# The loads of the value and output weights move from the sync queue to GpSimd's queue

## The chip, the cores and the metric

The kernel runs on all eight cores of one Trainium2 chip. A core has five engines with a program each: TensorE (PE, matrix products into PSUM), VectorE (DVE), ScalarE (ACT), GpSimd (POOL) and SyncE (SP, which here only issues DMA transfers). They meet through semaphores. Each engine works through its own program in order, so whatever stands behind a waiting instruction waits too. The metric is the device time of the slowest core, in microseconds; several runs are taken and the median counts.

## What is computed

A batch of 2 rows of 128 tokens with 256 features goes through three layers: cross-attention to 2048 context vectors, a state-space layer, and a mixture of experts. The change lies in the first:

```
x = x + xattn(layernorm(x), ctx)      # 16 heads, 8 key/value heads of 128, softmax over 2048
    q = xn @ Wq;  k = ctx @ Wk;  v = ctx @ Wv     (each k, v serves a pair of heads)
    out = softmax(q k^T / sqrt(128)) v;  y = out @ Wo
x = x + ssm(layernorm(x));  x = x + moe(layernorm(x))
```

All is float32. Eight cores share the tokens: a core has one batch row's context, a window of tokens and all the weights.

## The kernel before

The attention is done pair by pair (pairs 0 to 7, heads 2i and 2i+1, called the even and the odd head). Wk is folded into q, so a head's scores are products with the context itself, and the probabilities are multiplied with the context (`context sums`, into `pv_ps`) before Wv and Wo are applied. To keep float32 accuracy, operands are split into a high and a low part (`_hi`, `_lo`), and a product is three matmuls.

For one head, in order: TensorE makes four banks of scores; VectorE takes them with the mask into `probs` (line 1263) and finds the maximum `nmax` (1268); ScalarE makes the exponentials (1007). For pairs 2 to 6 the probabilities are then turned by DMA. ScalarE writes the high half-planes in 16 bits (`planes`, line 998), VectorE the low ones (1282), and SP transposes each into `pt16` (348): high and low of the first half, then of the second, four per head, eight per pair. There is one buffer of planes, so a half-plane of the next head may be written only when that of the head before has landed. TensorE's context sums of pair s (607 to 609) start two heads later and wait for the first half of both heads' planes (`plane_in`).

When the sums of a pair are done, ScalarE takes `outT` and `outT_hi` (1015, 1022), GpSimd makes `outT_lo` (405, `low_outT`), TensorE multiplies with the value weights (`project_v`) and later with the output weights (`project_out`), ScalarE takes `y_new` (1038), and GpSimd adds it to `yacc` (412, `add_y`).

The value and output weights of pair i, 320 KB, come into one buffer, `wvo_sb`. GpSimd splits them into `wvo_hi` and `wvo_lo` (399 and 401, `split_wvo`), of which there are two buffers. The next load may start when the split has read `wvo_sb`. GpSimd's program for iteration i is: `low_outT(i-2)`, `add_y(i-3)`, `split_wvo(i-1)`.

The order of each queue is written out by hand. SP's is, from the planes on:

```
for n in DMA_UNITS:                     # heads 4 to 13
    for half in range(2):
        for z in range(2):
            turn_plane(n, half, z)
    i, h = divmod(n, 2)
    if h == 0:
        load_wvo(i)
    elif h == 1 and i + 3 <= LAST:
        load_wqk(i + 3)
```

Of the kernel before, what the change touches and what calls it, by code (L numbers as in the profile page):

```python
# [69 lines left out]
def cross_attention_ssm_moe(nc, x, live_row, ctx, ctx_t, mask, wqk, wvo, wv_t, win_t, small_by_row, small_by_head, wout_t, w1, w2, out):  # L70
    with ExitStack() as stack:
        def sem(name):
            return stack.enter_context(nc.semaphore(name))
# [60 lines left out]
        wvo_sb = a_sb("wvo_sb", [P, WVO])  # L134
# [97 lines left out]
        ctx_in, wvo_in = sem("ctx_in"), sem("wvo_in")  # L232
# [13 lines left out]
        wvo_high, wvo_split = sem("wvo_high"), sem("wvo_split")  # L246
# [1 line left out]
        xnT_ps, xnT_ok, x1_ok, ahead_exp = (sem(n) for n in ("xnT_ps", "xnT_ok", "x1_ok", "ahead_exp"))  # L248

        q_ps, q_ok, qk_ps, qkhi_ok, qk_ok = (sem(n) for n in ("q_ps", "q_ok", "qk_ps", "qkhi_ok", "qk_ok"))  # L250
        wo_in = sem("wo_in")
        wv_in, wvo_fold_ps, wvo_fold_ok = sem("wv_in"), sem("wvo_fold_ps"), sem("wvo_fold_ok")
        fold_ps, fold_ok = sem("fold_ps"), [sem(f"fold_ok{h}") for h in range(2)]
        scores, masked, negmax, exps, any_ok = (sem(n) for n in ("scores", "masked", "negmax", "exps", "any_ok"))
# [24 lines left out]
        LAST = NKV - 1  # L279
# [15 lines left out]
        def half_of(half):  # L295
            return slice(half * HALF, (half + 1) * HALF)
# [18 lines left out]
        @block.sync  # L315
        def _(sp):
            sp.dma_start(x_sb[:], x).then_inc(x_in, 16)
            for j in range(NB):
                cols = slice(j * BANK, (j + 1) * BANK)
                sp.dma_start(ctxT_raw[:, cols], ctx_t[:, cols]).then_inc(ctxT_in[j], 16)  # L320
            sp.dma_start(wqk_sb[:, 1], wqk[1]).then_inc(wqk_in[1], 16)
            sp.dma_start(ctx_raw[:], ctx.rearrange("(n p) v -> p n v", p=P)).then_inc(ctx_in, 16)
            sp.dma_start(wvo_sb[:], wvo[0]).then_inc(wvo_in, 16)
            sp.wait_ge(qk_ps, 1)
            sp.dma_start(wqk_sb[:, 0], wqk[2]).then_inc(wqk_in[0], 16)
            sp.dma_start(wv_last[:], wv_t).then_inc(wv_in, 16)
            sp.dma_start(by_row[:], small_by_row).then_inc(vec_in, 16)
            sp.dma_start(by_head[:].rearrange("p k h -> p (k h)"), small_by_head.partition_broadcast(P)).then_inc(vec_in, 16)
            sp.dma_start(live_cols[:], live_row.partition_broadcast(P)).then_inc(vec_in, 16)
            sp.dma_start(wout[:], wout_t.rearrange("(j p) n -> p j n", p=P)).then_inc(wout_in, 16)  # L330
            sp.dma_start(win[:], win_t.rearrange("(k p) n -> p k n", p=P)).then_inc(win_in, 16)
            sp.dma_start(w1_sb[:], w1.rearrange("(k p) g h -> p k g h", p=P)).then_inc(w1_in, 16)

            def load_wqk(i):
                sp.wait_ge(qk_ps, i - 1)
                sp.dma_start(wqk_sb[:, i % 2], wqk[i]).then_inc(wqk_in[i % 2], 16)

            def load_wvo(i):
                sp.wait_ge(wvo_split, i)
                sp.dma_start(wvo_sb[:], wvo[i]).then_inc(wvo_in, 16)  # L340

            def turn_plane(n, half, z):
                i, h = divmod(n, 2)
                sp.wait_ge((plane_hi, plane_lo)[z], 2 * (n - 2 * FIRST) + half + 1)
                if h == 0 and half == 0 and z == 0:
                    sp.wait_ge(pv, 1 if i < FIRST + 2 else i - 1)
                cs = slice(half * ST // 2, (half + 1) * ST // 2)
                sp.dma_start_transpose(pt16[:, i % 2, cs, z, h], planes[:, z, half_of(half)]).then_inc(plane_in[half][z], 16)

            load_wvo(1)  # L350
            load_wqk(3)
            load_wqk(4)
            for z in range(2):
                sp.wait_ge(ctx16_lo, 2 * z + 2)
                sp.dma_start_transpose(c16[:, z], planes[:, z]).then_inc(c16_in[z], 16)
            for n in DMA_UNITS:
                for half in range(2):
                    for z in range(2):
                        turn_plane(n, half, z)
                i, h = divmod(n, 2)  # L360
                if h == 0:
                    load_wvo(i)
                elif h == 1 and i + 3 <= LAST:
                    load_wqk(i + 3)
            sp.wait_ge(qk_ps, LAST)
            sp.dma_start(wqk_sb[:, (LAST - 1) % 2, 0:2 * D], wvo[LAST][:, P:]).then_inc(wo_in, 16)

            sp.wait_ge(pv, LAST)
            sp.dma_start(w2_sb[:], w2).then_inc(w2_in, 16)
            sp.wait_ge(res_ok, 1)  # L370
            sp.dma_start(out.rearrange("t (q c) -> q t c", q=PARTS), res[:]).then_inc(out_sent, 16)
            sp.wait_ge(out_sent, 16)

        @block.gpsimd
        def _(pool):
# [17 lines left out]

            def split_wvo(i):

                pool.wait_ge(wvo_in, 16 * i + 16)
                if i >= 2:
                    pool.wait_ge(y_ps, i - 1)
                pool.tensor_tensor(wvo_hi[:, i % 2], wvo_sb[:], zero[:].broadcast_to([P, WVO]), ALU.add).then_inc(wvo_high, 1)  # L399
                pool.wait_ge(wvo_high, i + 1)  # L400
                pool.tensor_tensor(wvo_lo[:, i % 2], wvo_sb[:], wvo_hi[:, i % 2].bitcast(F32), ALU.subtract).then_inc(wvo_split, 1)  # L401

            def low_outT(s):
                pool.wait_ge(outThi_ok, s + 1)
                pool.tensor_tensor(outT_lo[:], outT[:], outT_hi[:].bitcast(F32), ALU.subtract).then_inc(outT_ok, 1)  # L405
# [35 lines left out]
            for i in range(NKV):  # L441
                if 2 <= i:
                    low_outT(i - 2)
                if 3 <= i:
                    add_y(i - 3)
                if i == 2:
                    split_wvo(1)
                    pool.wait_ge(wout_in, 16)
                    for j in range(NJ):
                        pool.tensor_scalar(wout[:, j], wout[:, j], normw[:, j:j + 1], 1.0, ALU.mult, ALU.mult).then_inc(wout_ok, 1)  # L450
                if i == 1:
                    split_wvo(0)
                    scale_ctx()
                    low_ctx16()

                    pool.wait_ge(vec_in, 48)
                    pool.tensor_tensor(skip[:], dskip.unsqueeze(2).broadcast_to([P, NH, OWN]),
                                       picks[:, CW:].unsqueeze(1).broadcast_to([P, NH, OWN]), ALU.mult).then_inc(skip_ok, 1)
                if 3 <= i:
                    split_wvo(i - 1)  # L460
# [778 lines left out]
        def _(dve):  # L1239
# [241 lines left out]

            v = misc_ps[:, 0:NH]
            _, pos, posl, _, e, lnu, um, lost, over_u, rest = (dtv[:, k] for k in range(10))
            dve.wait_ge(dt_abs, 1)
            nc.vector.tensor_scalar(pos, v, 0.0, None, ALU.max).then_inc(pos_ok, 1)
# [145 lines left out]
```

## Time and profile before

| | us |
|---|---|
| median of 3 runs | 175.18 (174.72 to 181.64) |
| the profiled execution | 174.14 |
| its span, core 3, the slowest | 172.3 |
| spans of all cores | 170.3 to 172.3 |
| TensorE busy, core 3 | 157.1 (91%) |
| VectorE, ScalarE, GpSimd busy | 115.0 (67%), 107.1 (62%), 66.8 (39%) |

The span is from the first to the last instruction of a core; the device time has some work around it. Busy times are sums over the span. An engine's idle time is charged to the semaphore that came last. DMA issues are not counted as busy; their durations are those of the issue, and a transfer lands later.

### The profile page before, as it was taken

Reading aid. Unit: us, or ns where it says so; the run is one execution under the profiler, and the core shown is the slowest. Engines: PE = TensorE matmul, PEld = TensorE weight load, DVE = VectorE, ACT = ScalarE, POOL = GpSimd, SP = SyncE. Lnnn points to the kernel's source line nnn. Section 1 sums busy time; section 2 is a strip of 40 time slices with the busy share of each in tenths; the row PEclk is TensorE's granted clock in tenths of the full one; section 3 lists DMA queues with packets and bytes.
Section 4 is the critical chain, followed back from the end, with each engine's and each line's share of the span. In section 5 each row is a group of like instructions: output and inputs, shape, how many; then the busy total and the mean of one; then the engine's idle time right before and its main releaser. Section 6 shows DMA issues by size and latency. Waiting matters only on the chain.

```text
span 172.3 us, 3163 instructions; the slowest of 8 cores (170.3 to 172.3 us)
## 1 busy us (share of the span) xinstructions
PE 157.1 (91%) x1116; PEld 125.9 (73%) x1116; DVE 115.0 (67%) x364; ACT 107.1 (62%) x174; POOL 66.8 (39%) x78
## 2 busy tenths in 40 slices
PE   5999999989999999599989986895999998999991
PEld 5867888958888768477867855573899897986550
DVE  0599997578597988558879766696242555754641
ACT  2376899763976875667389746946374720775620
POOL 2104992899000078009205900961091351141000
PEclk9999999999999999969999999999699999999999
DMA  5897899999089996999899779919605960000000
GB/s 134 223 309 200 270 308 315 332 221 165 20 160 175 229 209 116 222 178 211 134 202 220 116 177 195 177 27 242 134 2 177 344 211 4 0 0 4 0 4 8
DMA packets 51924, 27.47 MB, mean 159 GB/s; under 512 B 47172, under 2 KB 48196, under 8 KB 51524
## 3 DMA queue, kind: packets, MB, share of 16 engines
q1 hardware_dynamic: 51732, 26.94, 71.6%
q10 hardware_dynamic: 176, 0.33, 0.6%
q8 instruction: 9, 0.15, 0.4%
q14 instruction: 7, 0.06, 0.1%
HBM read 15.69 MB, written 0.03 MB: 91 GB/s over the span
## 4 chain that ended last, share of the span: by engine, by line
PE 33%; issue 28%; POOL 23%; DVE 5%; ACT 4%; DMA 4%; SPq 1%; POOLq 0%; DVEq 0%
POOL wvo_lo L401 6%; POOL yacc L412 5%; POOL wvo_hi L399 4%; PE tr_ps L571 3%; POOL outT_lo L405 3%; POOL planes L439 3%; PE sc_ps L584 2%; DMA pt<-planes 2%; PE sc_ps L550 2%; DMA x_sb<-in_x 2%; PE misc_ps L532 2%; PE sc_ps L554 2%; PE sc_ps L551 2%; PE sc_ps L962 2%; PE sc_ps L848 2%
## 5 line engine op out<-in xcount | busy, mean ns | idle before, releaser
L1263 DVE CUSTOM_DVE_ANT_0 probs<-sc_ps,pen 128x512 f32<-128x512 f32 x63 | 42.0, 685 | 5.3 <-issue 5.2
L1007 ACT ACTIVATE probs<-probs,nmax 128x2048 f32<-128x2048 f32 x16 | 32.2, 2010 | 10.6 <-DVE nmax L1268 10.3
L1282 DVE SCALAR_TENSOR_TENSOR planes<-probs,planes 128x1024 f16<-128x1024 f32 x20 | 27.0, 1348 | 9.3 <-ACT planes L998 6.1
L550 PE MATMUL sc_ps<-ctxT_hi,qk_hi 128*128 128x512 f32 x63 | 29.3, 465 | 0.0
L998 ACT ACTIVATE planes<-probs 128x1024 f16<-128x1024 f32 x20 | 21.0, 1057 | 10.9 <-DMA pt<-planes 10.0
L1274 DVE TENSOR_TENSOR pt<-tr_ps,pt 128x512 fp32r<-128x512 f32 x24 | 16.4, 688 | 15.8 <-ACT pt L986 15.7
L405 POOL TENSOR_TENSOR outT_lo<-outT,outT_hi 128x256 fp32r<-128x256 f32 x7 | 6.2, 880 | 50.6 <-ACT outT_hi L1022 50.6
L554 PE MATMUL sc_ps<-ctxT_hi,qk_lo 128*128 128x512 f32 x63 | 25.2, 400 | 0.2 <-DVE qk_lo L1252 0.2
L551 PE MATMUL sc_ps<-ctxT_lo,qk_hi 128*128 128x512 f32 x63 | 25.1, 399 | 0.0
L986 ACT CAST pt<-tr_ps 128x512 fp32r<-128x512 f32 x24 | 13.7, 591 | 11.6 <-PE tr_ps L571 11.3
L412 POOL TENSOR_TENSOR yacc<-yacc,y_new 128x256 f32<-128x256 f32 x14 | 13.2, 945 | 11.1 <-ACT y_new L1038 10.6
L607 PE MATMUL pv_ps<-pt,c 128*128 128x256 f16 x48 | 13.3, 278 | 2.7 <-DMA pt<-planes 2.7
L571 PE MATMUL tr_ps<-ident,probs 128*128 128x128 f32 x96 | 14.7, 279 | 0.5 <-DVE pt L1274 0.5
L554 PEld LDWEIGHTS sc_ps<-ctxT_hi,qk_lo 128*128 128x128 f32 x63 | 12.1, 192 | 3.5 <-DVE qk_lo L1252 0.7
L571 PEld LDWEIGHTS tr_ps<-ident,probs 128*128 128x128 f32 x96 | 11.7, 144 | 2.8 <-issue 1.4
L401 POOL TENSOR_TENSOR wvo_lo<-wvo_sb,wvo_hi 128x640 fp32r<-128x640 f32 x7 | 13.5, 1927 | 0.6
L607 PE MATMUL tr_ps<-pt,c 128*128 128x256 f16 x32 | 9.1, 284 | 4.4 <-DMA pt<-planes 4.4
L608 PE MATMUL pv_ps<-pt,c 128*128 128x256 f16 x48 | 13.1, 273 | 0.0
L609 PE MATMUL pv_ps<-pt,c 128*128 128x256 f16 x48 | 13.1, 273 | 0.0
L550 PEld LDWEIGHTS sc_ps<-ctxT_hi,qk_hi 128*128 128x128 f32 x63 | 12.2, 194 | 1.1
L584 PE MATMUL pv_ps<-pt,ctx_hi 128*128 128x512 f32 x32 | 12.5, 413 | 0.4 <-DVE pt L1274 0.4
L551 PEld LDWEIGHTS sc_ps<-ctxT_lo,qk_hi 128*128 128x128 f32 x63 | 12.3, 195 | 0.3
(268 smaller groups left out, 336.0 us busy)
## 6 DMA issues: line engine op xcount, KB each, us to landing
w_sb<-in_w SPq DMA_DIRECT2D x1, 3072.0 KB, 11.7
w_sb<-in_w SPq DMA_DIRECT2D x1, 2992.0 KB, 20.9
wqk_sb<-in_wqk SPq DMA_DIRECT2D x7, 320.0 KB, 5.1
wvo_sb<-in_wvo SPq DMA_DIRECT2D x7, 320.0 KB, 3.9
win<-in_win_t SPq DMA_DIRECT2D x1, 1288.0 KB, 12.8
ctxT_raw<-in_ctx_t SPq DMA_DIRECT2D x4, 256.0 KB, 7.2
pt<-planes SPq DMA_TRANSPOSE x40, 3.6
wout<-in_wout_t SPq DMA_DIRECT2D x1, 512.0 KB, 8.1
```

The source lines that it names most:

```text
L401: pool.tensor_tensor(wvo_lo[:, i % 2], wvo_sb[:], wvo_hi[:, i % 2].bitcast(F32), ALU.subtract).then_inc(wvo_split, 1)
L412: pool.tensor_tensor(yacc[:], yacc[:], y_new[:, h], ALU.add).then_inc(y_ok, 1)
L550: nc.tensor.matmul(score_bank(n, j), qk_hi[:, buf, cols], ctxT_hi[:, js], start=True, stop=False)
L551: nc.tensor.matmul(score_bank(n, j), qk_hi[:, buf, cols], ctxT_lo[:, js], start=False, stop=False)
L554: nc.tensor.matmul(score_bank(n, j), qk_lo[:, buf, cols], ctxT_hi[:, js], start=False, stop=True).then_inc(scores, 1)
L571: last = nc.tensor.transpose(turn_bank(m, g)[:, s * P:(s + 1) * P], probs[:, m % 2, t * P:(t + 1) * P], ident[:])
L607: nc.tensor.matmul(dst, c16[:, 0, t], high, start=(t == 0), stop=False)
L998: nc.scalar.activation(planes[:, 0, half_of(half)], probs[:, m % 2, half_of(half)], ACT.Copy, scale=RAISE).then_inc(plane_hi, 1)
L1007: nc.scalar.activation(probs[:, n % 2], probs[:, n % 2], ACT.Exp, bias=nmax[:, n % 2:n % 2 + 1], scale=1.0, accum_out=zsum[:, n:n + 1]).th ...
L1263: nc.vector.tensor_tensor_reduce(probs[:, n % 2, js], score_bank(n, j), pen[:, js], SCALE, -3e38, ALU.add, ALU.max, mx[:, n % 2, j:j + 1]) ...
L1274: nc.vector.tensor_tensor(buf[:, t4, 2 * P + c:3 * P + c], turn_bank(m, g).rearrange("p (s t) -> p s t", s=4), buf[:, t4, c:c + P].bitcast ...
L1282: nc.vector.scalar_tensor_tensor(out=planes[:, 1, half_of(half)], in0=probs[:, m % 2, half_of(half)], scalar=RAISE, in1=planes[:, 0, half_ ...
```

## The change

The six loads of pairs 1 to 6 leave SP's program. GpSimd issues each itself, right behind the split that frees the buffer, and the splits wait for a new semaphore, `wvo_next`. The load of pair 0 stays where it was, and so does that of pair 7, which has another form.

```
-            def load_wvo(i):
-                sp.wait_ge(wvo_split, i)
-                sp.dma_start(wvo_sb[:], wvo[i]).then_inc(wvo_in, 16)
...
-            load_wvo(1)
             load_wqk(3)
...
-                if h == 0:
-                    load_wvo(i)
-                elif h == 1 and i + 3 <= LAST:
+                if h == 1 and i + 3 <= LAST:
                     load_wqk(i + 3)
...
             def split_wvo(i):
 
-                pool.wait_ge(wvo_in, 16 * i + 16)
+                if i == 0:
+                    pool.wait_ge(wvo_in, 16)
+                else:
+                    pool.wait_ge(wvo_next, 16 * i)
                 if i >= 2:
                     pool.wait_ge(y_ps, i - 1)
                 pool.tensor_tensor(wvo_hi[:, i % 2], wvo_sb[:], zero[:].broadcast_to([P, WVO]), ALU.add).then_inc(wvo_high, 1)
                 pool.wait_ge(wvo_high, i + 1)
                 pool.tensor_tensor(wvo_lo[:, i % 2], wvo_sb[:], wvo_hi[:, i % 2].bitcast(F32), ALU.subtract).then_inc(wvo_split, 1)
+                if i + 1 < LAST:
+                    pool.wait_ge(wvo_split, i + 1)
+                    pool.dma_start(wvo_sb[:], wvo[i + 1]).then_inc(wvo_next, 16)
```

The first place is SP's program around pair 3: the last transposes of its even head, and then those of its odd head. In brackets stand the semaphores that an instruction waits for. Before:

```order
L348 DMA_TRANSPOSE pt16<-planes 128x8x128 [waits plane_hi]
L348 DMA_TRANSPOSE pt16<-planes 128x8x128 [waits plane_lo]
L340 DMA wvo_sb<-in_wvo 128x640 [waits wvo_split]
L348 DMA_TRANSPOSE pt16<-planes 128x8x128 [waits plane_hi]
L348 DMA_TRANSPOSE pt16<-planes 128x8x128 [waits plane_lo]
```

And now:

```order
L344 DMA_TRANSPOSE pt16<-planes 128x8x128 [waits plane_hi]
L344 DMA_TRANSPOSE pt16<-planes 128x8x128 [waits plane_lo]
L344 DMA_TRANSPOSE pt16<-planes 128x8x128 [waits plane_hi]
L344 DMA_TRANSPOSE pt16<-planes 128x8x128 [waits plane_lo]
L344 DMA_TRANSPOSE pt16<-planes 128x8x128 [waits plane_hi]
```

The load with its wait for `wvo_split` has gone from between the two heads; the odd head's transposes wait for their planes alone.

The second place is GpSimd's program in one iteration of the middle. Before:

```order
L412 TENSOR_TENSOR yacc<-yacc,y_new 128x256 [waits y_ok]
L399 TENSOR_TENSOR wvo_hi<-wvo_sb,zero 128x640 [waits y_ps,wvo_in]
L401 TENSOR_TENSOR wvo_lo<-wvo_sb,wvo_hi 128x640 [waits wvo_high]
L405 TENSOR_TENSOR outT_lo<-outT,outT_hi 128x256 [waits outThi_ok]
L412 TENSOR_TENSOR yacc<-yacc,y_new 128x256 [waits y_ok,y_read]
```

And now:

```order
L411 TENSOR_TENSOR yacc<-yacc,y_new 128x256 [waits y_ok]
L395 TENSOR_TENSOR wvo_hi<-wvo_sb,zero 128x640 [waits y_ps,wvo_next]
L397 TENSOR_TENSOR wvo_lo<-wvo_sb,wvo_hi 128x640 [waits wvo_high]
L400 DMA wvo_sb<-in_wvo 128x640 [waits wvo_split]
L404 TENSOR_TENSOR outT_lo<-outT,outT_hi 128x256 [waits outThi_ok]
L411 TENSOR_TENSOR yacc<-yacc,y_new 128x256 [waits y_ok,y_read]
```

The load stands between the split and the next pair's `outT_lo`, and the split waits for `wvo_next` in place of `wvo_in`.

## Rows read from the trace of the kernel before

**Rows 1.** Spans of the cores: core, span, mean granted TensorE clock.

```profile
core 2: 172.2 us, clock 1.000
core 3: 172.3 us, clock 0.980
```

**Rows 2.** TensorE's waits, core 3: us in total, times, longest.

```profile
PE tr_ps L607 <- DMA pt<-planes: 4.4, 2, 2.3
PE pv_ps L607 <- DMA pt<-planes: 2.7, 3, 2.0
...
PE misc_ps L497 <- POOL outT_lo L405: 0.7, 1, 0.7
```

**Rows 3.** TensorE's timeline: start, us, instruction, in brackets the wait ahead.

```profile
73.65 0.37 PE L607 MATMUL tr_ps<-pt,c 128*128 128x256 f16 x1 [2.17 <-DMA pt<-planes]
...
89.19 0.27 PE L607 MATMUL pv_ps<-pt,c 128*128 128x256 f16 x1 [0.58 <-DMA pt<-planes]
...
104.93 0.27 PE L607 MATMUL tr_ps<-pt,c 128*128 128x256 f16 x1 [2.27 <-DMA pt<-planes]
...
120.45 0.27 PE L607 MATMUL pv_ps<-pt,c 128*128 128x256 f16 x1 [1.97 <-DMA pt<-planes]
```

**Rows 4.** Chain that ended last, 108 to 124 us: start, us, what.

```profile
112.62 2.43 POOL wvo_lo L401
...
115.06 0.33 SPq L340
...
115.43 1.22 SPq L348
...
116.69 3.62 DMA pt<-planes
```

**Rows 5.** SP's waits.

```profile
SPq L340 <- POOL wvo_lo L401: 22.3, 5, 10.2
```

**Rows 6.** SP's timeline.

```profile
59.78 6.02 SPq L348 DMA_TRANSPOSE pt<-planes  x4
68.23 0.33 SPq L340 DMA_DIRECT2D wvo_sb<-in_wvo  x1
...
99.34 0.33 SPq L340 DMA_DIRECT2D wvo_sb<-in_wvo  x1
```

**Rows 7.** Lines 348 (issue in ns, landing in us) and 340 (landing).

```profile
L348 SPq DMA_TRANSPOSE pt<-planes x40: 1216/1318/2084, 46.4 to 120.0; - x40
...
DMA to landing us min/median/max: 3.1/3.6/5.8
...
DMA to landing us min/median/max: 3.0/3.6/9.5
```

**Rows 8.** VectorE's timeline: low planes of the odd heads of pairs 3, 4, 6.

```profile
65.51 1.27 DVE L1282 SCALAR_TENSOR_TENSOR planes<-probs,planes 128x1024 f16<-128x1024 f32 x1 [0.38 <-ACT planes L998]
...
81.62 2.58 DVE L1282 SCALAR_TENSOR_TENSOR planes<-probs,planes 128x1024 f16<-128x1024 f32 x1 [0.44 <-ACT planes L998]
...
111.90 1.72 DVE L1282 SCALAR_TENSOR_TENSOR planes<-probs,planes 128x1024 f16<-128x1024 f32 x1
```

**Rows 9.** Stretches of 4 us: length, busy (count) by engine, granted clock, DMA.

```profile
74.00:78.00 4.00, 4.00 (x22) 3.35 (x20) 2.39 (x7) 2.56 (x5) 0.85 (x2) 0.64 1.03 177
...
122.00:126.00 4.00, 4.00 (x24) 3.23 (x23) 1.52 (x5) 1.50 (x4) 1.18 (x2) 0.67 0.42 102
```

**Rows 10.** VectorE's timeline: the maxima of three heads.

```profile
55.69 0.16 DVE L1268 TENSOR_REDUCE nmax<-mx 128x1 f32<-128x4 f32 x1
...
62.01 0.16 DVE L1268 TENSOR_REDUCE nmax<-mx 128x1 f32<-128x4 f32 x1
...
68.99 0.16 DVE L1268 TENSOR_REDUCE nmax<-mx 128x1 f32<-128x4 f32 x1
```

**Rows 11.** GpSimd's timeline: what follows the first split, those of pairs 4 and 5.

```profile
30.66 2.00 POOL L431 TENSOR_SCALAR ctxT_raw<-ctxT_raw,ctx_scale 128x2048 f32<-128x2048 f32 x1 [3.65 <-ACT planes L1096]
...
108.05 1.76 POOL L405 TENSOR_TENSOR outT_lo<-outT,outT_hi 128x256 fp32r<-128x256 f32 x1 [8.74 <-ACT outT_hi L1022]
...
118.47 0.72 POOL L405 TENSOR_TENSOR outT_lo<-outT,outT_hi 128x256 fp32r<-128x256 f32 x1 [3.43 <-ACT outT_hi L1022]
```

More of the change, by code:

```diff
@@ L250, in cross_attention_ssm_moe @@
         q_ps, q_ok, qk_ps, qkhi_ok, qk_ok = (sem(n) for n in ("q_ps", "q_ok", "qk_ps", "qkhi_ok", "qk_ok"))
-        wo_in = sem("wo_in")
+        wo_in, wvo_next = sem("wo_in"), sem("wvo_next")
         wv_in, wvo_fold_ps, wvo_fold_ok = sem("wv_in"), sem("wvo_fold_ps"), sem("wvo_fold_ok")
```

## The prediction

> **What bounds the kernel now.** I read the spans of the cores first. Cores 2 and 3 end last, at 172.2 and 172.3 us, core 2 at a granted clock of 1.000 and core 3 at 0.980 [rows 1]. So the clock alone doesn't set the end. The views below are of core 3, the slowest.
>
> Then TensorE's waits. In the attention part (to about 142 us) the only large ones are for `pt<-planes`, the transposed planes of the probabilities: 4.4 + 2.7 = 7.1 us in five waits, and one of 0.7 us for outT_lo [rows 2]. TensorE's timeline places them: 2.17 us ahead of 73.65, 0.58 ahead of 89.19, 2.27 ahead of 104.93 and 1.97 ahead of 120.45; what is left for the fifth is 0.1 to 0.2 [rows 3]. Each is the first matmul of a pair's context sum (line 607), which needs the first half of the odd head's two planes.
>
> Why are these transposes late? The chain of waits names it at the last of them: wvo_lo on GpSimd, begun at 112.62 and 2.43 us long, ends at 115.05, SP's load of wvo_sb starts at 115.06, and the transpose that lands for TensorE starts its 3.62 us only at 116.69 [rows 4]. SP is an in-order queue. The load on line 340 waits for GpSimd's split, and the four transposes of the odd head stand behind it. SP's waits give 22.3 us for that line in five waits, the longest 10.2 [rows 5]. The longest lies at the start, ahead of load 1, before any plane exists. The other four, 12.1 us, are loads 3 to 6. SP's timeline shows one: the even head's transposes are done at 59.78 + 6.02 = 65.80 and the load goes at 68.23 [rows 6].
>
> Together this is a loop. Planes land, TensorE sums the pair, outT is taken, GpSimd makes outT_lo, adds y, splits the weights, and only then may SP send the odd planes of the pair after next. From the load at 68.23 to the one at 99.34 is 31.1 us for two pairs, 15.6 each [rows 6].
>
> **Part 1: the wait leaves SP.** I follow the later of the two planes that TensorE needs, the low one of the odd head's first half. It is ready when its VectorE instruction ends.
> - Pair 3: ready at 65.51 + 1.27 = 66.78, SP free at 65.80 [rows 6, 8]. SP sends the high plane first, 1.32 us (the median [rows 7]), so the low one goes at 67.1 and lands 3.6 us later (the median), at 70.7. TensorE arrives at 73.65 - 2.17 = 71.48 [rows 3]. Margin 0.8 us; the 2.17 us go.
> - Pair 4: ready at 81.62 + 2.58 = 84.20, lands at 87.8. TensorE arrives at 89.19 - 0.58 = 88.61. Margin 0.8; the 0.58 us go.
> - Pair 6: ready at 111.90 + 1.72 = 113.62, lands at 117.2. TensorE arrives at 120.45 - 1.97 = 118.48. Margin 1.3; the 1.97 us go. Pair 5 has the same order and a wait of the same kind, 2.27 us, and I take it as pair 6.
>
> So all the waits fit under work that is there, and the stalls are worth 7.1 us.
>
> **Part 2: the clock after a stall.** From 74 to 78 us the granted clock is 0.64 and from 122 to 126 it is 0.67, right behind the waits of 2.17 and 1.97 us [rows 9]. The levels are 1.2 and 2.4 GHz, so a mean of 0.64 over 4 us loses 4 x 0.36 = 1.4 us of full-speed work, the other 1.3. Without the waits I expect both back on core 3: 2.8 us. Core 2, which ends at nearly the same time, has none to get back [rows 1].
>
> **Part 3: what is late next.** From departure to next arrival TensorE needs (104.93 - 2.27) - 89.19 = 13.5 us a pair [rows 3]. VectorE and ScalarE form a loop of their own: maximum, exponential, high plane, low plane, next maximum. Its maxima come at 55.69, 62.01 and 68.99, ahead of the first stall: 13.3 us a pair [rows 10]. SP needs eight transposes of 1.32 us and a load of wqk, about 12. Three loops between 12 and 13.5 us no longer hide one another's jitter. The trace has no stretch of several pairs in which all run free. Bounds of what this gives back over four pairs: nothing, and each margin used up and as much again, about 4 us. I take 0.3 us a pair, 1.2 in all, nearest to the 0.1 to 0.7 us of the small waits [rows 2, 3].
>
> **Part 4: the DMA issue on GpSimd.** Six issues are added. Behind each stand outT_lo, the y sums and the next split; TensorE's project_v waits for outT_lo. After the split of pair 4 GpSimd idles 8.74 us before outT_lo, after that of pair 5 3.43 us, and after that of pair 0 3.65 us before the context is scaled [rows 11]. The splits of pairs 2 and 3 are like that of pair 4, and behind that of pair 1 nothing is due. No DMA issue by GpSimd is in this trace. The nearest row is SP's issue of the same load, from 115.06 to the next start at 115.43, under 0.4 us [rows 4]. From above I take GpSimd's longest operation on this buffer, 2.43 us. All lie under 3.43, so the part costs nothing on the path; where that cover is gone each costs up to 2.4 us. The wait for wvo_split in front is on an instruction that GpSimd itself just ended. The wait for wvo_next is for a transfer issued nearly a whole pair earlier, some 12 us, while the landings of wvo_sb took 3.0 to 9.5 us [rows 7]. It costs nothing.
>
> VectorE and GpSimd do lengthen each other here: low planes took 2.58 and 1.72 us where another took 1.27, and outT_lo took 1.76 and 0.72 [rows 8, 11]. An issue could be held in the same way; with 1.3 us on top of 2.43 it would be 0.3 us over the cover in two of six places.
>
> The Trainium skill's page SBUF — State Buffer, section Who interferes with whom, speaks against this change. A DMA that GpSimd issues has its descriptors written by GpSimd, and VectorE in a two-port mode locks it out; the page advises another queue. No row here shows such an issue. By that rule the load lands later by one VectorE operation and nothing waits for it, so the sum is the same by either.
>
> **Part 5: the transfer itself.** The 320 KB no longer stand ahead of the odd head's transposes on SP, which can only help them. Against it, the load now goes right behind the split on another queue and can meet the odd low plane in flight. The transposes landed after 3.1 to 5.8 us, median 3.6 [rows 7]; the bounds are 0.5 us less and 2.2 us more in each pair, of which the margins cover 0.8. I take zero, nearest to the median, and keep 2 us less and 4 us more for the range. Behind pair 6 the last loads (wo_in, w2) come earlier, and from 142 us on nothing is touched.
>
> **The sum.** On core 3: 7.1 + 2.8 - 1.2 = 8.7 us. On core 2 without the clock: 7.1 - 1.2 = 5.9, if its stalls are those of core 3, plus what its waits for outT_lo give, since outT on ScalarE stands behind a plane that waits for a transpose; 0.7 is one such wait [rows 2], two make 1.3, so 7.2. The slowest core sets the time and I take 7.2. The profiled execution took 174.1 us with a span of 172.3; they become 166.9 and 165.1. The median of the runs is 175.2, 1.1 above it: **168.0 us**.
>
> **Rivals.**
> (a) The other loops bind. The step of 68.99 - 62.01 = 6.98 us between two maxima may be the true one: 14.0 us a pair against 15.6 gives 4 x 1.6 = 6.4 us. If the hand-over between this loop and SP adds 0.7 a pair, 14.7 us remain and the gain is 3.6: 171.6 us. For it speaks that VectorE is busy 67% of the span; against it, that the shorter step, 6.32, is there as well.
> (b) The change frees SP, but the transposes stay late, because the planes are: their writer waits for the half before to land. Then SP's 12.1 us only change their name, and the time stays at some 174 us. Against it: in pair 3 the low plane was ready at 66.78, and SP came to it only after the load at 68.23 [rows 6, 8].
> (c) Slower: GpSimd is held by its own DMA issue. It costs from 3.4 us on and decides at about 7: then 7 - 3.65 at the start and 7 - 3.43 behind the split of pair 5 take back 6.9 of 7.2 us. At 10 us each it is 6.4 + 6.6 + three times 1.3 = 16.9 against 7.2: 185 us. No row of GpSimd on this buffer is above 2.43 us.
> (d) No jitter is given back, the clock stays up on all cores and the loads no longer slow the transposes: 10 us or more, 165 us or less.
>
> The Trainium skill's page DMA: Bandwidth & Descriptors, section Specifications, puts the first byte of a DMA issued by GpSimd at about 1 us, and by SP at 0.6. No row here shows it; by that figure (c) would not come near its point.
>
> **How the numbers follow.** The forecast, 165 to 170.5 us, 0.62. (d) 0.08. (a), 170.5 to 172.5, 0.13. (b), 172.5 to 178, 0.12. (c) 0.05. The range 164.5 to 172.5 leaves out (b), (c) and some of (d), about 0.2. About 2% is what a measurement here can tell from no change; the bound is 171.7. Two thirds of (a) are faster by more: 0.62 + 0.08 + 0.09 = 0.79. Within 2%: 0.04 + 0.12 = 0.16. Slower: 0.05.
>
> **What would show it.** Right: SP has no wait for wvo_lo; TensorE's waits for pt<-planes are under 1.5 us together; no 4 us of the pairs has a granted clock of 0.6; the first matmuls of the pair sums come 13.5 to 14 us apart; GpSimd's issue is under 2.5 us and its next outT_lo still waits for outT_hi. If those matmuls stay 15 us apart and VectorE or ScalarE wait for nmax or planes, it is (a). If TensorE waits for transposes whose planes came late, (b). If it waits for outT_lo behind a DMA issue, (c). I would also be wrong if the time outside the span, 1.8 us now, grew with the third queue.

## The result, and the profile after

The changed kernel takes 172.2 us (median of 4 runs, 171.9 to 174.9), the kernel before 175.1 in the same rounds. The ratio is 0.984, 95% interval 0.980 to 0.987: 1.6% or 2.9 us faster, where 7.2 us were forecast (168.0 us, from 165 to 170.5). The profiled execution took 172.1 us with a span of 170.4. In this and the sections below, runs in which one die was held at a lower clock are left out of the ratios.

First the spans of all cores after, to read beside [rows 1].

```profile
core 0: 170.4 us, clock 0.990
core 1: 164.7 us, clock 1.000
core 2: 170.2 us, clock 0.990
core 3: 164.4 us, clock 0.998
core 4: 164.9 us, clock 1.000
core 5: 165.5 us, clock 1.000
core 6: 166.1 us, clock 0.996
core 7: 167.1 us, clock 1.000
```

Core 3 gained 7.9 us, core 2 only 2.0. The eight spans lay between 170.3 and 172.3 before (mean 171.5) and have a mean of 166.7 now. So the mean core gained 4.8 us and the slowest 1.9, and the other 2.9 us went into a spread that was not there. In the two other runs that count the slowest was core 6 (170.8) and core 7 (170.4). It is a different core each time. In the profile above, the two slowest cores, 0 and 2, are also the ones with a mean clock of 0.990; the six others have 0.996 to 1.000.

What SP waits for, core 3. The row of [rows 5] has no successor: nothing waits for wvo_lo here. Line 344 is the line 348 of before.

```profile
SPq L344 <- ACT planes L997: 14.7, 7, 5.9
...
SPq L344 <- DVE planes L1281: 4.5, 8, 1.1
```

GpSimd's issue of the load, line 400 on core 0 (issue in ns, least, median, most; landing in us).

```profile
L400 POOL DMA_DIRECT2D wvo_sb<-in_wvo x6: 553/570/767, 27.8 to 114.5; - x6
...
DMA to landing us min/median/max: 3.3/5.3/7.8
```

TensorE's waits from 45 to 125 us, as in [rows 2]: core 3, then core 2, then core 0.

```profile
PE misc_ps L496 <- POOL outT_lo L404: 1.4, 2, 0.8
PE tr_ps L606 <- DMA pt<-planes: 0.9, 2, 0.7
...
PE misc_ps L496 <- POOL outT_lo L404: 3.2, 2, 2.4
PE tr_ps L606 <- DMA pt<-planes: 1.3, 2, 1.0
...
PE tr_ps L606 <- DMA pt<-planes: 3.7, 1, 3.7
PE misc_ps L496 <- POOL outT_lo L404: 1.8, 1, 1.8
```

The first matmuls of the pair sums on core 3, as in [rows 3].

```profile
72.48 0.27 PE L606 MATMUL tr_ps<-pt,c 128*128 128x256 f16 x1 [0.70 <-DMA pt<-planes]
...
85.79 0.28 PE L606 MATMUL pv_ps<-pt,c 128*128 128x256 f16 x1
...
100.36 0.27 PE L606 MATMUL tr_ps<-pt,c 128*128 128x256 f16 x1 [0.20 <-DMA pt<-planes]
...
113.83 0.27 PE L606 MATMUL pv_ps<-pt,c 128*128 128x256 f16 x1
```

They come (113.83 - 72.48) / 3 = 13.8 us apart, where it was 15.6. Core 3 is what the prediction described. Core 0 is not. Its two transposes of the first half of pair 3's odd head, sent at 67.6 and 69.0, landed 6.9 and 6.5 us later. The second ended a wait of 3.67 us of TensorE at the first sum, and the granted clock of the stretch behind it fell to 0.61, which is the 1.2 GHz level for most of it, as in [rows 9]. The rows of the two transposes, then the wait and the stretch:

```profile
L344 SPq DMA_TRANSPOSE pt<-planes x1: 1339/1339/1339, 67.6 to 67.6; - x1
...
DMA to landing us min/median/max: 6.9/6.9/6.9
...
L344 SPq DMA_TRANSPOSE pt<-planes x1: 1567/1567/1567, 69.0 to 69.0; - x1
...
  PE tr_ps L606: 3.7, 1
...
DMA to landing us min/median/max: 6.5/6.5/6.5
```

```profile
75.64 0.32 PE L606 MATMUL tr_ps<-pt,c 128*128 128x256 f16 x1 [3.67 <-DMA pt<-planes]
```

```profile
76.00:80.00 4.00, 4.00 (x21) 3.25 (x20) 2.34 (x7) 2.66 (x5) 1.45 (x2) 0.61 1.10 234
```

Core 2 shows another path. The prediction knew it (outT on ScalarE stands behind a plane that waits for a transpose), but counted it only as a wait that goes, not as one that the load can lengthen. Four rows of GpSimd's timeline, the transpose of line 344 that is in flight with the load, and two rows of ScalarE's:

```profile
95.98 2.42 POOL L397 TENSOR_TENSOR wvo_lo<-wvo_sb,wvo_hi 128x640 fp32r<-128x640 f32 x1
98.70 0.56 POOL L400 DMA_DIRECT2D wvo_sb<-in_wvo  x1 [0.30 <-POOL wvo_lo L397]
108.63 0.95 POOL L404 TENSOR_TENSOR outT_lo<-outT,outT_hi 128x256 fp32r<-128x256 f32 x1 [9.38 <-ACT outT_hi L1021]
109.55 0.73 POOL L411 TENSOR_TENSOR yacc<-yacc,y_new 128x256 f32<-128x256 f32 x1
```

```profile
L344 SPq DMA_TRANSPOSE pt<-planes x1: 1347/1347/1347, 98.4 to 98.4; - x1
...
DMA to landing us min/median/max: 8.3/8.3/8.3
```

```profile
106.69 1.06 ACT L997 ACTIVATE planes<-probs 128x1024 f16<-128x1024 f32 x1 [4.03 <-DMA pt<-planes]
107.65 0.46 ACT L1014 ACTIVATE outT<-pv_ps,unscale 128x256 f32<-128x256 f32 x1
```

The transpose sent at 98.4 carries the high plane of the odd head's second half. TensorE doesn't need it at once, but ScalarE may write the next unit's high plane into that buffer only when it has landed, at 98.4 + 8.3 = 106.7. ScalarE's program has outT behind this plane. outT_hi, GpSimd's outT_lo (108.63) and TensorE's project_v follow, and TensorE stands 2.4 us for outT_lo. The clock falls behind this wait too:

```profile
110.00:114.00 4.00, 4.00 (x18) 2.56 (x17) 2.23 (x4) 3.53 (x5) 3.79 (x4) 0.57 0.72 97
```

The load isn't alone with that transpose: by the packet records an instruction fetch (program code brought in by DMA) of 16 KB, begun at 99.8, took one DMA engine for 1.9 us. On this core the two can't be told apart.

Over all eight cores, from 45 to 125 us, TensorE's wait for the planes fell from 6.3 to 1.6 us on the mean, and its wait for outT_lo rose from 0.8 to 1.6.

### The profile page after: what moved, and what is told of

Its sections match the earlier page's. It is cut to its first block, busy times and chain, and to the rows that moved or that the text cites. A ratio compares the mean times of both kernels' runs of the same rounds, so it can differ in the third digit from the quotient of the medians.

```text
span 170.4 us, 3163 instructions; the slowest of 8 cores (164.4 to 170.4 us)
## 1 busy us (share of the span) xinstructions
PE 156.0 (92%) x1116; PEld 125.5 (74%) x1116; DVE 115.8 (68%) x364; ACT 106.7 (63%) x174; POOL 67.8 (40%) x84
## 4 chain that ended last, share of the span: by engine, by line
PE 45%; ACT 15%; issue 12%; DVE 11%; DMA 11%; SPq 3%; POOL 1%; ACTq 0%; DVEq 0%; POOLq 0%
DMA pt<-planes 11%; ACT probs L1006 7%; PE tr_ps L570 5%; ACT planes L997 4%; DVE planes L1281 4%; SPq L344 3%; PE sc_ps L549 3%; PE tr_ps L645 3%; PE sc_ps L553 2%; PE sc_ps L550 2%; PE pv_ps L583 2%; PE misc_ps L531 2%; PE sc_ps L583 2%; PE sc_ps L961 2%; PE sc_ps L847 2%
## 5 line engine op out<-in xcount | busy, mean ns | idle before, releaser
L1281 DVE SCALAR_TENSOR_TENSOR planes<-probs,planes 128x1024 f16<-128x1024 f32 x20 | 28.0, 1398 | 10.0 <-ACT planes L997 8.1
L404 POOL TENSOR_TENSOR outT_lo<-outT,outT_hi 128x256 fp32r<-128x256 f32 x7 | 5.4, 765 | 48.9 <-ACT outT_hi L1021 48.9
L411 POOL TENSOR_TENSOR yacc<-yacc,y_new 128x256 f32<-128x256 f32 x14 | 12.2, 870 | 8.1 <-ACT y_new L1037 7.6
L397 POOL TENSOR_TENSOR wvo_lo<-wvo_sb,wvo_hi 128x640 fp32r<-128x640 f32 x7 | 11.8, 1683 | 0.5
```

Of the source, the lines that this page charges most:

```text
L1281: nc.vector.scalar_tensor_tensor(out=planes[:, 1, half_of(half)], in0=probs[:, m % 2, half_of(half)], scalar=RAISE, in1=planes[:, 0, half_ ...
```

## Experiments

All eight-core kernels, each in five rounds. "Ratio" is against the kernel before in the same rounds, with its 95% interval. The first question was whether the load costs the gain ("my theory" in the expectations) or a loop without slack does, whatever the load does (rival 1); rival 3 blames GpSimd's queue as such.

**No loads.** The loads of pairs 2 to 6 are left out and the splits reuse the weights of pair 1, so the output of those pairs is not that of the reference.

```diff
-                    pool.wait_ge(wvo_next, 16 * i)
+                    pool.wait_ge(wvo_next, 16)
...
-                if i + 1 < LAST:
+                if i == 0:
```

> The changed kernel with the loads of pairs 2 to 6 left out (those pairs reuse the weights of pair 1, so the output is not the reference's); everything else stays. My theory: the load in flight on GpSimd's own queue lengthens the odd head's transposes, worst on a different core each time, and the slowest core sets the time. Then without loads transposes land within 5.5 us, no core waits over 1.5 us for the planes, all eight cores end at 163 to 167.5 us of span and the time is 167 to 169 us. Rival 1, instruction fetches and other jitter of a loop without slack: a core or two still end at 170 us and the time stays at 171 to 172.5 us. Rival 2, the other loops bind on all cores: all cores stay at 168 us or more.

Measured: ratio 0.960 (0.953 to 0.966), or 168.1 us on the scale of 175.1. Of the profile, core 4 ends at 163.0 us and two others at 167.5 and 169.5, so the jitter is not all gone, and transposes still landed after up to 6.7 us, where I had said 5.5. No wait for the planes is above 1.4 us. Over the runs that count the slowest core is 2.2 us above the mean one. My theory holds for the time, and rival 1 may have a part.

**Two raw buffers, SP's queue.** The second buffer lies in the memory of `pt1`, idle in pairs 3 to 6.

```diff
+            wvo_2nd = sbuf_in(idle_pt1)("wvo_2nd", [P, WVO])
...
+        def wvo_raw(i):
+            return wvo_2nd if i in (3, 5) else wvo_sb
+
+        def load_wvo_by(eng, i):
+            eng.wait_ge(wvo_split, i if i < 3 else i - 1)
...
+            eng.dma_start(wvo_raw(i)[:], wvo[i]).then_inc(wvo_in[i % 2], 16)
...
-                sp.wait_ge(wvo_split, i)
-                sp.dma_start(wvo_sb[:], wvo[i]).then_inc(wvo_in, 16)
+                load_wvo_by(sp, i)
```

> From the kernel before: SP's load keeps its queue and its place ahead of the odd head's transposes, but pairs 3 and 5 get a second raw buffer, so the load waits only for the split of one pair earlier. This takes the wait away alone. My theory: the load then goes right behind the even head's transposes and ahead of the odd ones, on the same queue, so it delays the low plane by less than 1 us and gives no long landing; 168 to 170 us. Rival 1 (jitter of a loop without slack, whatever the load does): 171 to 172.5 us, as the changed kernel. Rival 3 (the queue as such: GpSimd's queue costs, a hardware queue does not): 167.5 to 169 us.

Measured: 0.964 (0.956 to 0.971), and 0.956 (0.948 to 0.964) when it ran again with the runs of the second question. That is 168.7 and 167.4 us on the scale of 175.1. Taking away SP's wait alone gives 6.4 to 7.7 us, near the forecast 7.2, though not by its terms: TensorE still waits 2.5 and 1.2 us for the planes on the mean core (6.3 before), and a part of the gain is the clock (mean granted 0.986 before, 0.997 and 0.998 here). No landing of a transpose is above 6.5 us.

**The load behind the odd head's transposes, SP's queue, one buffer.**

```diff
-                if h == 0:
+                if h == 1 and i + 3 <= LAST:
+                    load_wqk(i + 3)
+                if h == 1:
                     load_wvo(i)
-                elif h == 1 and i + 3 <= LAST:
-                    load_wqk(i + 3)
```

> From the kernel before: SP's load, on the same queue and with the same single buffer, moved behind the odd head's four transposes. My theory: the wait is met by then, nothing that PE waits for is behind the load but the next even head's transposes, which come over 1 us later: 167.5 to 169 us, no PE wait for planes above 1.5 us. Rival 1: 171 to 172.5 us. Rival 3 (queue as such): 167.5 to 169 us, as mine.

Measured: 0.983 (0.977 to 0.989), or 172.1 us. Both my theory and rival 3 miss, and rival 1 has the time (171 to 172.5): SP's own queue costs as much here as GpSimd's in the changed kernel. The load, now also behind that of the query and key weights, meets the next even head's transposes (up to 7.3 us). It lands later too, and GpSimd's splits wait 1.3 us for it on the mean core, so this run has two costs.

**GpSimd's load behind the next outT_lo.**

```diff
                     low_outT(i - 2)
                 if 3 <= i:
+                    next_wvo(i - 1)
                     add_y(i - 3)
```

> From the changed kernel: GpSimd's load, still on its own queue, moved to behind the next pair's outT_lo, about 10 us later, when the even head's transposes are in flight. My theory (a load in flight on another queue lengthens the transposes that it meets): the even head's are hit instead; they are needed later, but the planes' buffer is held by them, so about half of the loss remains: 170 to 171.5 us. Rival 1: 171 to 172.5 us. Rival 3: the queue costs the same at any moment, 171.5 to 172.5 us.

Measured: 0.992 (0.986 to 0.998), worse than all three said. The load also comes too late for the split that needs it: GpSimd's splits wait 7.7 us for it on the mean core. So this run mixes two costs and doesn't tell the theories apart.

**Each load twice.**

```diff
                     pool.dma_start(wvo_sb[:], wvo[i + 1]).then_inc(wvo_next, 16)
+                    if i >= 2:
+                        pool.wait_ge(pv, 2)
...
+                        pool.dma_start(wvo_2nd[:], wvo[i + 1]).then_inc(twice_in, 16)
```

> The changed kernel, with each load of pairs 3 to 6 issued twice on GpSimd's queue, the second time into idle memory. It doubles the suspected traffic and adds four issues of 0.6 us. My theory: transposes in flight with the two are longer again, 7 to 10 us at worst, PE's waits for the planes 2 to 6 us more per core, ratio 0.99 to 1.01. Rival 1 (jitter of the loop, whatever the load does): ratio 0.98 to 0.985, as the changed kernel.

Measured: 1.004 (0.996 to 1.012), as my theory said and rival 1 did not. The transposes of core 5 (span 176.1) and the waits of core 0:

```profile
L346 SPq DMA_TRANSPOSE pt<-planes x40: 1215/1313/6259, 47.2 to 124.0; - x40
...
DMA to landing us min/median/max: 3.1/3.6/10.3
```

```profile
PE tr_ps L613 <- DMA pt<-planes: 5.2, 2, 5.0
PE misc_ps L503 <- POOL outT_lo L411: 2.0, 1, 2.0
```

**The changed kernel on the same chip.**

> The changed kernel as it is, on the same chip and in the same rounds as the next three. Both theories expect a ratio of 0.98 to 0.985 against the kernel before, with one to three cores some 4 us behind the others, and others at 164 to 165 us of span.

Measured: 0.984 (0.976 to 0.992). With no load, one load and two loads behind the split the ratio is 0.960, 0.984 and 1.004. One load on this queue at this place costs 0.020 to 0.024, or about 4 us of the slowest core, of which four extra issues of 0.6 us can explain little (the next outT_lo waits for outT_hi, not for them). The step from none to one is the size of what is missing from the forecast. TensorE's waits for planes and outT_lo together go the same way: 1.3 us on the mean core with no load, 3.2 to 4.2 with one (three profiles), 5.9 with two.

The second question is what about the load costs: GpSimd's queue (theory Q in the expectations), the moment at which its data move (theory M), or the single buffer (theory B). The packet records give, for each kernel, when the load's first data move, counted from the issue of the odd head's first transpose (median of the loads of pairs 3 to 6 on eight cores). Beside it stand TensorE's waits for the planes and for outT_lo (mean of eight cores, 45 to 125 us):

| kernel | queue | first data, us | wait for planes, us | wait for outT_lo, us | ratio |
|---|---|---|---|---|---|
| changed (three profiles) | GpSimd | 4.6, 3.8, 4.8 | 1.6, 2.1, 2.2 | 1.6, 2.1, 1.0 | 0.984, 0.984, 0.976 |
| two buffers, in place (two) | SP | 0.6, 0.6 | 2.5, 1.2 | 0.5, 0.2 | 0.964, 0.956 |
| between the high planes (two) | ScalarE | 0.1, 0.2 | 2.1, 2.0 | 0.3, 0.3 | 0.970, 0.968 |
| behind both high planes | ScalarE | 2.7 | 2.3 | 0.1 | 0.962 |
| ahead of the split | GpSimd | 0.7 | 1.1 | 0.1 | 0.962 |
| behind the split, two buffers | GpSimd | 4.4 | 3.0 | 1.2 | 0.967 |
| amid the odd head's four | SP | 5.0 | 0.0 | 4.1 | 0.981 |

With data from 3.8 us on the wait for outT_lo is 1.0 to 4.1 us, on either queue, and with earlier data 0.1 to 0.5. The times follow less clearly: late data gave 0.967 to 0.984, early data 0.956 to 0.970.

**ScalarE's queue.** All from here on have the two raw buffers.

```diff
+                        high_plane(n - 1, 0)
+                        if 4 <= i:
+                            load_wvo_by(act, i - 1)
+                        high_plane(n - 1, 1)
```

> From the version with two raw buffers: the loads of pairs 3 to 6 are issued by ScalarE on its hardware queue, between the odd head's two high planes, about when GpSimd issues them in the changed kernel. This parts the moment and the other queue from GpSimd's queue as such. My theory (any transfer on another queue that is in flight with the odd head's transposes lengthens them): as the changed kernel, ratio 0.98 to 0.985, transposes up to 7 us. Rival 3 (GpSimd's queue with its late start and packets of 5120 bytes is what costs): ratio 0.96 to 0.97, as with SP's queue and two buffers, transposes up to 5.5 us.

Measured: 0.970 (0.961 to 0.979), and 0.968 (0.964 to 0.973) when repeated. This looked like rival 3, but the packet records show the data some 4 us earlier than in the changed kernel: the run had changed two things.

**Amid the odd head's transposes, SP's queue.**

```diff
+                i, h = divmod(n, 2)
                 for half in range(2):
                     for z in range(2):
                         turn_plane(n, half, z)
-                i, h = divmod(n, 2)
-                if h == 0:
-                    load_wvo(i)
-                elif h == 1 and i + 3 <= LAST:
+                    if h == 1 and half == 0:
+                        load_wvo(i)
+                if h == 1 and i + 3 <= LAST:
                     load_wqk(i + 3)
```

> Two raw buffers, SP's own queue, and the load moved from ahead of the odd head's four transposes to between its first half (for which PE waits) and its second. My theory: the first half then goes out without 320 KB ahead of it, and the load can only meet the second half, which PE needs 2 us later: ratio 0.955 to 0.965, slightly better than with the load ahead of all four. If what counts is that anything at all stands between the transposes, the ratio is the same, 0.9635 within 0.005.

Measured: 0.981 (0.974 to 0.988), against both. I had thought only of the first half, for which TensorE waits. No core waits for the planes now, but the second half's transposes stand behind the load in the same queue. The waits on core 4 show what they hold back:

```profile
PE misc_ps L507 <- POOL outT_lo L415: 4.3, 2, 3.2
PE sc_ps L564 <- DVE qk_lo L1264: 0.5, 1, 0.5
```

**GpSimd's queue, ahead of the split.**

```diff
+                if 3 <= i < LAST:
+                    load_wvo_by(pool, i)
                 if 3 <= i:
                     split_wvo(i - 1)
```

> Two raw buffers; the loads of pairs 3 to 6 are issued by GpSimd on its own queue as in the changed kernel, but ahead of the split of the pair before instead of behind it, 3 to 4 us earlier. In the changed kernel their data move from 5 us behind the odd head's first transpose on, here they would from 1 to 2 us. Theory M (the moment counts: data that meet the odd head's second half delay ScalarE's high plane, outT behind it and outT_lo for PE): ratio 0.96 to 0.972, PE's waits for outT_lo under 1 us on the mean core. Theory Q (GpSimd's queue as such counts): ratio 0.98 to 0.985, as the changed kernel.

Measured: 0.962 (0.954 to 0.970), as theory M said. At this moment GpSimd's queue costs no more than SP's. ScalarE's timeline on core 4, the same half of the same pair as in the rows of core 2 above: no idle time ahead of the high plane or of outT. The early moment isn't free either: on core 7 of this run one transpose took 8.8 us to land and TensorE stood 2.9 us for the planes.

```profile
100.72 1.06 ACT L1015 ACTIVATE planes<-probs 128x1024 f16<-128x1024 f32 x1
101.68 0.46 ACT L1032 ACTIVATE outT<-pv_ps,unscale 128x256 f32<-128x256 f32 x1
```

**ScalarE's queue, late.** Three places: behind both high planes, behind the copy of q, behind the exponential.

```diff
                         for half in range(2):
                             high_plane(n - 1, half)
+                        if 4 <= i:
+                            load_wvo_by(act, i - 1)
```

> Two raw buffers; the loads of pairs 3 to 6 are issued by ScalarE on its hardware queue, but behind both of the odd head's high planes, 2.5 to 4 us later than in the run with ScalarE before, so that their data move when those of the changed kernel do. Theory M (the moment): ratio 0.978 to 0.988, PE's waits for outT_lo 1.5 us or more on the mean core. Theory Q (GpSimd's queue as such): ratio 0.96 to 0.972.

> The run with ScalarE's queue behind both high planes, with the issue moved on behind the copy of q, just ahead of the exponential, some 3 us later, so that the data move 5 us and more behind the odd head's first transpose, as in the changed kernel. Theory M (the moment): ratio 0.978 to 0.988. Theory Q (GpSimd's queue as such costs): ratio 0.96 to 0.97.

The first gave 0.962 (0.955 to 0.969), the second a median of 174.5 us from 169.0 to 183.1 and no ratio. Neither had the moment that it was meant to have (first data at 2.7 and 2.6 us), since the issue goes out while the instruction ahead of it still runs. They don't tell M from Q.

> Two raw buffers, loads of pairs 3 to 6 on ScalarE's queue, issued behind the even head's exponential of the next pair. In the two runs with ScalarE before, the issue went out with the instruction ahead of it, about 1 us behind the odd head's first transpose at the latest; here it should go at +3 to +4 us, as in the changed kernel. Theory M (the moment): ratio 0.975 to 0.985. Theory Q (GpSimd's queue as such costs): ratio 0.96 to 0.97.

This one has the moment: first data at 5.5 us. On its chip cores 2 and 3 were granted a clock of 0.87 to 0.88 in all runs, of the kernel before too, so its times (177.3 against 177.9) say nothing. The mean span of cores 0, 1, 4 and 5 is 168.6 us against 171.95 before, 3.4 less; in the form behind both high planes, on another chip, the same four cores are 6.9 less. ScalarE's timeline on core 4 has the load's issue, and the wait of core 2 above again:

```profile
98.42 0.33 ACTq L324 DMA_DIRECT2D wvo_2nd<-in_wvo  x1
...
104.92 1.06 ACT L1010 ACTIVATE planes<-probs 128x1024 f16<-128x1024 f32 x1 [2.98 <-DMA pt<-planes]
105.88 0.46 ACT L1027 ACTIVATE outT<-pv_ps,unscale 128x256 f32<-128x256 f32 x1
```

```profile
PE misc_ps L507 <- POOL outT_lo L415: 4.3, 4, 1.9
```

The six cores other than 2 and 3 wait 2.1 to 4.3 us for outT_lo. Theory Q falls by the profile: another queue, at the late moment, shows the same waits.

**GpSimd's queue behind the split, two buffers.**

```diff
                 if 3 <= i:
                     split_wvo(i - 1)
+                if 3 <= i < LAST:
+                    load_wvo_by(pool, i)
```

> The run with GpSimd's queue ahead of the split, with one edit: the loads of pairs 3 to 6 stand behind the split again, as in the changed kernel, while the two raw buffers stay. Theory M (the moment counts): ratio 0.978 to 0.988, as the changed kernel. Theory B (the single buffer counts, since the load of the changed kernel has less time to land): ratio 0.96 to 0.97.

Measured: 0.967 (0.961 to 0.974), and the changed kernel in the same rounds 0.976 (0.971 to 0.981). Repeated on the chip of the run before, cores 0, 1, 4 and 5 are 5.0 us below before on the mean, and its data began at 3.5 us, not 4.4. That lies between M and B. The wait for outT_lo came back with the late moment (1.2 us, against 0.1 ahead of the split), as M has it. But the two ratios on this queue, 0.962 ahead of the split and 0.967 behind it, come from two chips and have overlapping intervals, so in the time the moment alone isn't shown here. A part of the changed kernel's cost may belong to the single buffer, and this stays open.

**Both loads ahead of the odd head.**

```diff
                 if h == 0:
                     load_wvo(i)
-                elif h == 1 and i + 3 <= LAST:
-                    load_wqk(i + 3)
+                    if i > 2 and i + 2 <= LAST:
+                        load_wqk(i + 2)
```

> Two raw buffers, SP's queue, and the load of the next query and key weights moved too, from behind the odd head's transposes to right behind the load of the value weights, ahead of them. By theory M the weights behind the odd head's transposes cost like the changed kernel's load, so the ratio falls by up to 0.01, to 0.945 to 0.955, unless the doubled transfer ahead of the odd head delays its first half by more than the 1 us of margin; then 0.965 to 0.98.

Measured: 1.062 (1.056 to 1.068). The wait is a new one: the query and key weights go out one head later than before and come too late for their own pair, so the run tells nothing of M. TensorE on core 0:

```profile
PE tr_ps L542 <- DMA wqk_sb<-in_wqk: 13.8, 3, 6.6
```

Five versions with two buffers and the full output are faster than both kernels by their ratios (0.956 to 0.970). The lowest is the simplest, the load on SP's queue in its old place, but its intervals overlap those of the others.

## Why the prediction was wrong

- **Part 1 was right on core 3**, where the waits for the planes went from 7.1 to 0.9 us. On the mean core they went from 6.3 to 1.6. SP's wait is gone, and the same wait removed in another way gave 6.4 to 7.7 us for the forecast 7.2.
- **Part 2 was half right.** Core 3's clock rose from 0.980 to 0.998. But stalls elsewhere put a slow stretch back: 0.61 on core 0 behind 3.67 us, and 0.57 on core 2 behind 2.4 us, which had none before.
- **Part 3 was about right** on core 3: sums 13.8 us apart, and waits for planes of at most 0.7 us. By its own terms SP's loop is some 11.2 us and not 12, which changes nothing.
- **Part 4 was right.** The issue took 0.55 to 0.77 us and 0.30 ahead of it, and outT_lo waited for outT_hi. The first data moved 1.2 to 3.4 us behind the issue, later than the 1 us that the prediction quotes from the Trainium skill's page DMA: Bandwidth & Descriptors, section Specifications. The measurement decides, and (c) still didn't come.
- The page SBUF — State Buffer of the Trainium skill, section Who interferes with whom, has it that VectorE can hold up the descriptors of a DMA that GpSimd issues. Here GpSimd's queue ahead of the split gave 0.962, as SP's did, so at that moment the rule costs nothing that shows. Behind the split it isn't tested: whether VectorE holds up the load there, and so makes its data late, stays open.
- **Part 5 is the step that failed.** It set the transfer's own cost to "zero, nearest to the median". Measured by no load, one and two: 0.020 to 0.024 of the time, some 4 us of the slowest core, as much as the prediction had kept for its range and not put into its sum. The median is the wrong row, since the slowest of eight cores sets the time and a late landing on any of them counts. And the place was named too narrowly, as the odd low plane in flight. The second half counts too, by way of ScalarE's high plane, outT and outT_lo.
- **The sum for core 2** had a second term of the wrong sign: two waits for outT_lo were to go and give 1.3 us (two of 0.7 make 1.4). On core 2 they had been 2.4 us and became 3.2. Its waits for the planes fell from 7.1 to 1.3, as forecast, and its clock from 1.000 to 0.990, some 1.7 us. That leaves 5.8 - 0.8 - 1.7 = 3.3 us, an estimate from these rows, of which 2.0 were measured.
- **The sum took one core for all eight.** Over the runs that count, the mean core gained 4.0 and 5.1 us in the two later sets with the changed kernel, and 7.1 without the loads: the load costs the mean core 2 to 3 us. The rest is spread. The slowest core lay 1.6 to 2.1 us above the mean one before and 3.2 to 4.1 in these two sets. Slack that is gone doesn't do this by itself: with no loads the spread was 2.2, with two buffers on SP's queue 2.1 and 2.5, on GpSimd's behind the split 2.3. Why it is wider in the changed kernel is not shown.
- **Rival (a)** had nearly the right time (171.6) and the wrong reason. Its loops don't bind at 14.7 us, since sums come 13.8 apart and four kernels reach 0.956 to 0.964. That its number fits is luck. Rival (c) didn't come: no issue held GpSimd.

The Trainium skill's page DMA: Bandwidth & Descriptors, section Issuing engines are not separate DMA queues, says that DMAs issued by SP, ScalarE and GpSimd run on the same 16 DMA engines and interleave. The runs agree as far as they go: at an early moment SP's, ScalarE's and GpSimd's queues gave 0.956 to 0.970, and at a late one all three made TensorE wait for outT_lo. The waits follow where in the train of transposes the data fall, and no run shows that they follow whose queue carries them.

## What to carry to other kernels

Moving a load to another queue frees the waiting engine but not the DMA engines: before it is costed at zero, ask which transfers its data will be in flight with, and follow the latest consumer of each, buffers to be freed included. Where the slowest of several cores sets the time, cost the late landings of any core, not the median of one. A second buffer in memory that is idle at the time, which removes the wait and leaves the transfer where it was, was worth about twice the move (3.6 and 4.4% against 1.6 to 2.4%).

## What was not expected of the hardware

- A transposing DMA alone lands after 3.3 us on the mean (3.7 at most; the changed kernel, 108 transposes of eight cores). With a load's packets in flight it was 3.9 (at most 7.7), with an instruction fetch 4.1 (at most 5.2), with both 4.7 (at most 8.3).
- The load's first data moved 1.2 to 3.4 us after GpSimd's issue (median 2.1; the changed kernel, pairs 3 to 6), 0.9 to 1.5 after SP's in the kernel before (0.95), and 1.1 to 2.5 with two buffers (1.25).
- A DMA that ScalarE issues goes out while the instruction ahead of it still runs: 98.42 beside an exponential that began at 98.41.
